# Attention scores: the four block products of a two-head item reordered, off-diagonal ones first

**Profiler page.** How to read it: one execution, slowest core, us unless ns; L and a number is a source line. 1 busy time by engine, 2 the same in 40 slices (tenths; PEclk the granted TensorE clock), 3 DMA queues, 4 the chain that set the end, 5 groups by cost and what they waited for, 6 DMA issues and landing times.

```text
span 510.5 us, 17312 instructions
## 1 busy us (share of the span) xinstructions
PE 477.8 (94%) x6274; PEld 393.8 (77%) x6274; DVE 420.7 (82%) x1111; ACT 396.9 (78%) x1062; POOL 345.9 (68%) x561
## 2 busy tenths in 40 slices
PE   2548799999999999999999999999999999999995
PEld 1437688888888888888888888888888888888863
DVE  5897698888888898888888898888888898888721
ACT  3644688888888888888888888888888888887773
POOL 7264657777777777778777777777777777755443
PEclk9999999999999999999999999999999999999999
DMA  4664746656547566655465566655556566552000
GB/s 124 195 140 117 188 122 152 161 136 156 134 119 162 130 151 156 160 139 145 105 168 128 148 154 160 156 141 143 139 128 147 138 152 161 133 132 44 15 13 22
DMA packets 64281, 67.79 MB, mean 133 GB/s; under 512 B 6828, under 2 KB 59180, under 8 KB 59484
## 3 DMA queue, kind: packets, MB, share of 16 engines
q1 hardware_dynamic: 64196, 66.68, 53.0%
HBM read 44.90 MB, written 21.23 MB: 130 GB/s over the span
## 4 chain that ended last, share of the span: by engine, by line
PE 89%; DVE 3%; ACT 3%; DMA 2%; issue 2%; SPq 0%; POOL 0%; DVEq 0%; POOLq 0%; ACTq 0%
PE m L841 23%; PE oT_ps L911 17%; PE scoreT_ps L887 13%; PE score_ps L867 12%; PE scoreT_ps L892 5%; PE score_ps L861 5%; PE m L953 3%; PE m L996 3%; PE m L1014 3%; PE m L926 2%; PE m L1021 1%; PE m L962 1%; DMA qstack<-mT 1%; ACT probs L499 1%; DVE negmax L625 1%
## 5 line engine op out<-in xcount | busy, mean ns | idle before, releaser
L625 DVE TENSOR_REDUCE negmax<-score_ps 128x2 f32<-128x512 f32 (+1 forms) x384 | 249.7, 678 | 46.4 <-PE score_ps L867 43.7
L499 ACT ACTIVATE probs<-scoreT_ps 128x512 f32<-128x512 f32 x384 | 216.5, 603 | 74.2 <-PE scoreT_ps L887 48.0
L394 POOL TENSOR_TENSOR fours<-lower,upper 128x512 f32<-128x512 f32 x64 | 81.7, 1276 | 54.1 <-ACT upper L549 54.1
L841 PE MATMUL m<-we_hl,xnT_hl 128*128 128x512 f32 x384 | 114.6, 420 | 0.0
L867 PE MATMUL score_ps<-kstack,qstack 72*128 72x128 bf16 (+1 forms) x1024 | 103.8, 224 | 5.6 <-DVE negmax L625 5.5
L887 PE MATMUL scoreT_ps<-qstack,kstack 123*128 123x128 bf16 (+1 forms) x1024 | 102.0, 221 | 3.3 <-DMA qstack<-mT 2.6
L911 PE MATMUL oT_ps<-probs,vaug 128*32 128x256 f32 (+1 forms) x2048 | 96.7, 329 | 0.2 <-ACT probs L499 0.2
L887 PEld LDWEIGHTS scoreT_ps<-qstack,kstack 123*128 123x128 bf16 (+1 forms) x1024 | 68.1, 98 | 26.5 <-ACT probs L499 15.4
L911 PEld LDWEIGHTS oT_ps<-probs,vaug 128*32 128x32 f32 x2048 | 57.3, 109 | 29.1 <-ACT probs L499 0.4
L549 ACT ACTIVATE upper<-m,weight 128x128 f32<-128x128 f32 x256 | 73.1, 376 | 8.2 <-PE m L841 8.2
L867 PEld LDWEIGHTS score_ps<-kstack,qstack 72*128 72x128 bf16 (+1 forms) x1024 | 72.1, 100 | 8.8 <-DVE negmax L625 7.6
(11 more groups left out here) (81 smaller groups left out, 649.7 us busy)
## 6 DMA issues: line engine op xcount, KB each, us to landing
kstack<-scratch SPq DMA_DIRECT2D x93, 192.0 KB
scratch<-parts SPq DMA_DIRECT2D x64, 192.0 KB, 2.4
qstack<-scratch SPq DMA_DIRECT2D x62, 192.0 KB
qstack<-scratch SPq DMA_DIRECT2D x31, 256.0 KB
x_sb<-in_x SPq DMA_DIRECT2D x32, 128.0 KB, 2.3
scratch<-parts SPq DMA_DIRECT2D x32, 128.0 KB, 1.9
out<-out_sb SPq DMA_DIRECT2D x32, 128.0 KB, 3.7
qstack<-mT SPq DMA_DIRECT2D x64, 8.0 KB, 2.1
```

The costliest lines, as they stand in the source:

```text
L394: g.tensor_tensor(fours[:, :, q, :], lower[:, :, q, :], upper[:, :, q, :], ALU.add).then_inc(pool_sum, 1)
L499: a.activation(o, i, ACT.Exp, scale=SCALE).then_inc(act_exp, 1)
L625: v.tensor_reduce(o, score_ps[n % 2][:].rearrange("p (h k) -> p h k", h=w), axis=AX.X, op=ALU.max, negate=True).then_inc(dve_max, 1)
L841: ins = tn.matmul(o, l, r, start=first, stop=l is low)
```

**Timings so far.**

| what | before |
|---|---|
| time, median of 3 runs | 514.56 us (514.52 to 515.17) |
| span of the profiled execution, first to last instruction | 510.5 us |
| mean granted TensorE clock in it | 0.998 of full speed |
| TensorE matmul busy | 477.8 us (94%) |
| TensorE weight loads busy (beside the matmuls) | 393.8 us (77%) |
| VectorE busy | 420.7 us (82%) |
| ScalarE busy | 396.9 us (78%) |
| GpSimd busy | 345.9 us (68%) |

**Task.**

```python
def attn(x, Wq, bq, Wk, bk, Wv, bv, Wo, bo):         # x is the layer-normed input
    q, k, v = (heads(x @ W.T + b) for W, b in ((Wq, bq), (Wk, bk), (Wv, bv)))   # 16 heads of 8
    scores = jnp.einsum('bhqd,bhkd->bhqk', q, k) / math.sqrt(8)
    scores = jnp.where(jnp.tril(ones(256, 256)), scores, -jnp.inf)
    out = jnp.einsum('bhqk,bhkd->bhqd', jax.nn.softmax(scores, axis=-1), v)
    return merge(out) @ Wo.T + bo

def ffn(x, gate_w, We):
    top_val, top_idx = jax.lax.top_k(jnp.einsum('btd,ed->bte', x, gate_w), 2)
    y_all = jnp.einsum('btd,edm->btem', x, We)
    return jnp.sum(take_along(y_all, top_idx) * jax.nn.softmax(top_val)[..., None], axis=2)

result = x + attn(xn, ...) + ffn(xn, ...)
```

**Modification.** In items with two heads of two blocks each, the two loops change places: the outer one is now the block, the inner one the head. In the score items the order of blocks stays (off-diagonal, then diagonal); in the transposed ones it is turned as well, so that there too the off-diagonal blocks come first. Each product keeps its operands and its place in the PSUM bank.

```diff
@@ score_item @@
                 else:
-                    for c in range(2):
-                        h = head(grp, 2 * (j - 1) + c)
-                        for q, top in ((0, MAX_ROW), (1, ALL_ROWS)):
+                    for q, top in ((0, MAX_ROW), (1, ALL_ROWS)):
+                        for c in range(2):
+                            h = head(grp, 2 * (j - 1) + c)
                             ins = tn.matmul(ps[:, c * S + q * P:c * S + (q + 1) * P], qs[0:top, h, P:S],
                                             ks[0:top, h, q * P:(q + 1) * P], start=True, stop=True)
@@ scoreT_item @@
                 if j < 2:
-                    for c in range(2):
-                        h = head(grp, 2 * j + c)
-                        for q, top in ((0, ALL_ROWS), (1, MAX_ROW + MAX_PARTS)):
+                    for q, top in ((1, MAX_ROW + MAX_PARTS), (0, ALL_ROWS)):
+                        for c in range(2):
+                            h = head(grp, 2 * j + c)
                             ins = tn.matmul(ps[:, c * S + q * P:c * S + (q + 1) * P], ks[0:top, h, 0:P],
                                             qs[0:top, h, q * P:(q + 1) * P], start=True, stop=True)
```

**Outcome.** The kernel needs nearly the same time, 0.46% less.

| | before | after |
|---|---|---|
| median of 20 runs | 514.74 us (512.39 to 517.36) | 512.75 us (511.3 to 514.99) |
| ratio | 1 | 0.9954, 95% interval 0.994 to 0.9968 |
| span of the profiled execution | 510.5 us | 511.0 us |
| one slot in mid-kernel | 14.40 us | 14.32 us |

A forecast was written before the change was run, and what follows sets the result against it. TensorE was taken to bound the kernel. 2.3 us saved inside items, less up to 1.1 us given back between neighbours, was put at about 1.6 us: 514.56 - 1.6 = 513.0 us, range 511.3 to 515.0.

The forecast's parts named there:

- TensorE sets the end: Whole kernel: TensorE bounds it, 89% of the chain of waits, so a nanosecond per item there is paid in full.
- The price of a change: Mixed items, score and transposed: 6 to 7 ns excess each, 3.4 us in all, 2.2 ns per change of row count.
- The changes given back at the ends of items: Transposed items, now from 74 to 123 rows: up to two new changes between neighbours, giving back up to 1.1 us.
- 2.3 us saved inside items: Inside the 512 mixed items: three changes of row count become one, two of three go, 2.3 us less.
- the excess belongs to the entry and exit of an item: Rival, item boundaries: new boundaries add 2.2 ns to each of 512 items, 515.7 us; slower had chance 0.11.
- heads and blocks are what matters: Rival, mixed items: excess comes from which heads and blocks are read; stays at 514.6 us; within 0.2% had chance 0.31.

**Why the prediction came out on the right side, and which of its terms were off.**

**The main cause.** On TensorE a product whose row count differs from that of the product ahead of it holds the next one up for about 3 ns more: 58 to 60 ns from start to start in place of 55 to 56, for 128 columns at a granted clock of 1.00 (2.4 GHz). The change takes such differences from 59 to 26 in each slot (one turn of the kernel's loop over the sequences). A slot falls from 14.40 to 14.32 us, which over the 28 or so steady slots is 2.2 us; from the third slot to the end the profiled execution was 2.3 us shorter. The medians fell by 2.0 us, from 514.74 to 512.75, and the ratio puts it at 2.4 us (0.9954, 0.994 to 0.9968). Two kernels show that it is the row count and not the order of heads, blocks or places in the bank: with the heads crossed but the rows still alternating the slot stayed at 14.40 us, and with the old order but 123 rows everywhere it fell to 14.30 us, as it did with the changed order and 123 rows everywhere. What inside the engine takes the 3 ns, no run here shows.

**"TensorE sets the end" held, but not everywhere.** The prediction held that TensorE bounds the kernel, so that a nanosecond saved in an item is paid in full. Its ground, that all four kinds of item follow each other without gaps, went further than the timeline lines it pointed to, which show two kinds; the trace bears it out for the others. In mid-kernel TensorE shows work all the time, and a saving in most places is paid in full. In one stretch it is not. VectorE, as the timeline of the changed kernel shows, starts on an item of row maxima at 254.71 and works without a gap until 257.05 + 0.68 = 257.73 us:

```profile
254.71 1.29 DVE L625 TENSOR_REDUCE negmax<-score_ps 128x2 f32<-128x512 f32 x2 [0.31 <-PE score_ps L867]
255.92 0.35 DVE L755 RECIPROCAL rden<-m 128x32 f32<-128x32 f32 x1
256.18 0.63 DVE L625 TENSOR_REDUCE negmax<-score_ps 128x4 f32<-128x512 f32 x1
256.73 0.41 DVE L761 TENSOR_TENSOR o_sb<-m,rden 128x256 f32<-128x256 f32 x1
257.05 0.68 DVE L662 TENSOR_TENSOR lower<-m,weight 128x512 f32<-128x512 f32 x1
```

The last of these empties the PSUM bank that the input transposes write, and TensorE's timeline has them right behind it, at 257.79:

```profile
254.29 0.39 PE L867 MATMUL score_ps<-kstack,qstack 72*128 72x128 bf16 x4
...
257.52 0.39 PE L867 MATMUL score_ps<-kstack,qstack 72*128 72x128 bf16 x4
257.79 0.44 PE L926 MATMUL m<-ident,xn 128*128 128x128 f32 x2
```

From the score item at 254.29, which VectorE reduces at 254.71, to the transposes at 257.79 it is 3.50 us. Before, it was 3.51 us:

```profile
252.46 0.39 PE L867 MATMUL score_ps<-kstack,qstack 72*128 72x128 bf16 x4
...
255.97 0.43 PE L926 MATMUL m<-ident,xn 128*128 128x128 f32 x2
```

VectorE had the same chain:

```profile
252.89 1.29 DVE L625 TENSOR_REDUCE negmax<-score_ps 128x2 f32<-128x512 f32 x2 [0.36 <-PE score_ps L867]
...
255.22 0.68 DVE L662 TENSOR_TENSOR lower<-m,weight 128x512 f32<-128x512 f32 x1
```

The transposes came 0.07 us behind the chain's end at 255.90, and 58 ns behind the last score product, the distance of any changed product: both engines arrived together. What the items of this stretch saved turned into a wait: that last step is now 91 ns, 33 ns a slot more, some 0.9 us over the kernel. With three of the items back in the old order it was 74 ns, and the slot was 14.32 us as well. The waits of the page do not list this one, being so short; it shows only in the distance of single products. The share of 94% for TensorE did not tell that a second chain ended within 0.07 us of it in one place. The prediction had no term for it.

**The price of a change.** The prediction took it from the busy time of items: 6 to 7 ns more for a mixed one, over three changes, 2.2 ns each. Single products show about 3 ns. The busy time of an item holds only three of its four distances, and the fourth product's change is paid between two items, where the row does not look: the excess of 6 to 7 ns was that of two changes and not of three. Measured against products that all have the same row count, which start 55.9 ns apart and not 55.3, a change removed is worth 2.2 to 2.4 ns (130 to 140 ns for 59, with the wait ahead of the transposes taken out).

**The changes given back at the ends of items: this step failed.** The prediction charged up to 1.1 us for new differences where a transposed item now starts at 74 and ends at 123 rows. Counted off the trace there were 11 between neighbours before and 10 after. It had seen that the old order went from 123 to 123 into a transposed item, and counted 74 before 72, and 74 before the 123 of a four-head item, as no difference. With the blocks of the transposed items alone turned back the slot stayed at 14.32 us. So the give-back was nil.

**The sum.** Forecast were 2.3 us saved inside items less part of 1.1, and 1.6 us was called the middle, which gave 513.0 us; the middle of 2.3 and 2.3 - 1.1 is 1.75. Measured were 512.75 us and a gain of 2.0 us by the medians, 2.4 by the ratio. By the parts that the trace shows, 33 changes fewer make some 90 ns a slot, less 33 ns of waiting; that leaves 57, and the slot fell by 80. The remaining 23 ns or so lie at the steps between single-precision products and behind them (some 13 to 16 of them in one place, where six of the expert products take about 1487 ns from first to next group in place of 1500), and why is open. Over 28 slots, 2.5 us less 0.9 plus 0.6 come to 2.2 us. That the forecast time lay so near is in part luck: a cost charged in the wrong place stood in for a wait that was not foreseen.

**The other side.** One rival was that the excess belongs to the entry and exit of an item, so that the kernel would slow down to 515.7 us. The single products refute it: of the four distances of a mixed score item the second and the fourth fell from 58 to 55 ns. The other was that heads and blocks are what matters, so that nothing would move. The kernel with crossed heads refutes it.

**The level of the distances, and the weight loads.** The distance is 55.3 ns behind unchanged products, and 55.9 ns with equal rows throughout, both at a granted clock of 1.00. The page "TensorE: Matmul & The Clock Gate" of the Trainium skill (Part 1, "Wait — 56ns, not 53.3ns?") gives 55.6 ns between back-to-back matmuls of 128 columns at 2.4 GHz. The trace agrees. The size of a product is not what costs here, as the weight loads of the score products before, by shape, show:

```profile
L867 PEld LDWEIGHTS score_ps<-kstack,qstack 123*128 123x128 bf16 x512 | 51.2, 100 | 0.3
L867 PEld LDWEIGHTS score_ps<-kstack,qstack 72*128 72x128 bf16 x512 | 50.8, 100 | 8.5 <-DVE negmax L625 7.6 <-issue 0.5
```

They take 100 ns for 72 rows and for 123. The same page of the Trainium skill (Part 2, "Step-by-step: what each phase is for") says that the row count does not matter to the time of a weight load. The trace agrees.

**What to carry to other kernels.**

Where matmuls run back to back, sort those of one group so that neighbours have the same row count, or give all of them the same one where the data allow: here it was worth 2 to 3 ns for each change beside some 55 ns for a product, and no work was added by the reordering. Count the neighbours across the borders of the loops too, from the trace's order, before charging a reordering for them. And before a few nanoseconds on the busiest engine are multiplied by their count, look whether another engine's gapless chain ends just behind a wait in the same stretch; and judge changes under 1% by the distance between repeated instructions, not by one profiled span.

**What was not expected of the hardware.**

- A change of row count between neighbouring matmuls costs about 3 ns, up or down (72 to 123, 123 to 74), and the same for a difference of only two rows (behind a product of 72 rows that follows one of 74, the next starts 58 or 59 ns later). It is paid in the start of the product after the changed one.
- Products that all take 123 rows start 55.9 ns apart; in the mixed kernels those without a change start 55.3 ns apart. Why the uniform stream is the slower one of these is open.
- Steady slots repeat to about 0.01 us, with 14.30 and 14.32 us in different kernels. A few in each profile are longer; the longest, by 0.65 us, has a wait of 0.5 us for ScalarE in it.
- The first 100 us of an execution moved by up to 5 us between profiles. Waits for DMA are one part of it, the granted clock is another: in the changed kernel it was 0.50 for 3.4 us behind such a wait, and six of the eight profiles have a longer stretch at 0.50, of 13.7 us from about 30 us on, which the profiles of the kernel before and the changed kernel lack. The spread of 5 us among executions of the kernel before goes with their mean granted clock (512.7 to 513.9 us at 0.998, 515.7 to 518.6 us at 0.975 to 0.979); that it all comes from there is not shown.
